# A graph network's second layer: the first head begun with a running maximum over 20 of 26 tiles, and rescaled at pair ten

**Trace summary.** How to read it: one execution, slowest core, us unless ns; L and a number is a source line. 1 busy time by engine, 2 the same in 40 slices (tenths; PEclk the granted TensorE clock), 3 DMA queues, 4 the chain that set the end, 5 groups by cost and what they waited for, 6 DMA issues and landing times.

```text
span 694.2 us, 9595 instructions; the slowest of 8 cores (684.4 to 694.2 us)
## 1 busy us (share of the span) xinstructions
PE 658.9 (95%) x3570; PEld 334.7 (48%) x3570; DVE 457.5 (66%) x795; ACT 360.4 (52%) x770; POOL 124.9 (18%) x152
## 2 busy tenths in 40 slices
PE   6897999699999989999999897999999999999998
PEld 2343444244444434444456744555555555555554
DVE  6996977666744474345634276997997798689141
ACT  5895985645666741313430326985755554655010
POOL 2462522622331600000000195000000000000000
PEclk9999999899999999999999997999999999999999
DMA  8995598888878734604650590120000000000001
GB/s 248 322 254 161 161 300 252 273 249 249 250 238 255 176 119 86 137 1 106 137 122 1 133 314 27 48 74 31 1 0 1 1 1 1 0 1 1 1 0 50
DMA packets 67454, 83.03 MB, mean 120 GB/s; under 512 B 28368, under 2 KB 35536, under 8 KB 67408
## 3 DMA queue, kind: packets, MB, share of 16 engines
q1 hardware_dynamic: 67408, 82.43, 42.2%
HBM read 75.27 MB, written 0.85 MB: 110 GB/s over the span
## 4 chain that ended last, share of the span: by engine, by line
PE 62%; DMA 16%; DVE 15%; ACT 3%; issue 3%; POOL 0%; SPq 0%; DVEq 0%; ACTq 0%; POOLq 0%
PE z_ps L1407 31%; PE z_ps L1265 19%; DMA m_reg<-adjT_in 14%; PE o_ps L1317 6%; PE o_ps L1478 4%; DVE bst L660 2%; DVE x_reg L684 1%; DVE m_reg L684 1%; DMA x_reg<-x_in 1%; PE z_ps L1478 1%; DVE x_reg L683 1%; DVE h_reg L665 1%; DVE own_reg L684 1%; DVE dot_junk L720 1%; DVE m_reg L712 1%
## 5 line engine op out<-in xcount | busy, mean ns | idle before, releaser
L1407 PE MATMUL z_ps<-s_reg,x_reg 128*128 128x416 f16 x1248 | 221.6, 339 | 2.2 <-ACT s_reg L1212 1.3
L1407 PEld LDWEIGHTS z_ps<-s_reg,x_reg 128*128 128x128 f16 x1248 | 121.4, 98 | 101.0 <-issue 3.7
L1265 PE MATMUL z_ps<-x_reg,h_reg 128*128 128x512 fp8e4 x496 | 111.9, 383 | 2.8 <-DVE m_reg L756 2.8
L1265 PE MATMUL z_ps<-m_reg,h_reg 128*128 128x512 fp8e4 (+1 forms) x576 | 109.4, 348 | 4.5 <-DVE m_reg L756 2.7
L1265 PE MATMUL z_ps<-own_reg,h_reg 128*128 128x512 fp8e4 x384 | 88.2, 387 | 12.2 <-DVE m_reg L756 6.4
L1265 PEld LDWEIGHTS z_ps<-m_reg,h_reg 128*128 128x128 f16 x576 | 55.7, 99 | 50.3 <-issue 8.3
L1265 PEld LDWEIGHTS z_ps<-x_reg,h_reg 128*128 128x128 f16 x496 | 48.5, 99 | 61.6 <-DVE m_reg L684 3.2
L1203 ACT ACTIVATE s_reg<-h_reg 128x832 f16<-128x832 f32 x51 | 46.0, 902 | 60.0 <-PE z_ps L1407 56.4
L1317 PE MATMUL o_ps<-m_reg 128*128 128x512 f16 x312 | 70.9, 379 | 0.0
L956 DVE SCALAR_TENSOR_TENSOR h_reg<-h_reg,m_reg 128x416 f32<-128x416 f32 x104 | 63.7, 651 | 9.8 <-ACT h_reg L1196 9.7
L1196 ACT ACTIVATE h_reg<-o_ps,m_reg 128x416 f32<-128x416 f32 x104 | 66.7, 697 | 0.7 <-PE o_ps L1392 0.6
(11 more groups left out here) (154 smaller groups left out, 725.4 us busy)
## 6 DMA issues: line engine op xcount, KB each, us to landing
m_reg<-adjT_in SPq DMA_DIRECT2D x78, 512.0 KB, 5.9
s_reg<-x_in SPq DMA_DIRECT2D x26, 256.0 KB, 3.1
x_reg<-x_in SPq DMA_DIRECT2D x12, 512.0 KB, 9.4
h_reg<-adjT_in SPq DMA_DIRECT2D x13, 416.0 KB, 10.3
s_reg<-W_in SPq DMA_DIRECT2D x20, 256.0 KB, 6.7
m_reg<-W_in SPq DMA_DIRECT2D x16, 256.0 KB, 2.5
m_reg<-adjT_in SPq DMA_DIRECT2D x13, 256.0 KB, 3.7
x_reg<-a_in SPq DMA_DIRECT2D x4, 512.0 KB, 6.5
```

Source lines behind the costliest of these rows:

```text
L1265: mm = nc.tensor.matmul(z_ps[:, k, 0:width(n)], h0[:, 2 * p + u, s, k * P:(k + 1) * P], a_buf(g)[:, u, 0:width(n)], start=p == 0 and u == ...
L1407: mm = nc.tensor.matmul(z_ps[:, k, 0:OWN], h1[:, 2 * p + u, hs, k * P:(k + 1) * P], hl_ring[:, q % HL_RING, ps, u], start=p == 0 and u == ...
```

**Timings so far.**

| | before |
|---|---|
| median of 3 runs | 745.37 us (701.14 to 771.74) |
| the profiled execution's own time | 696.1 us |
| its span, slowest core | 694.2 us (all cores 684.4 to 694.2) |
| busy TensorE / VectorE / ScalarE / GpSimd | 658.9 / 457.5 / 360.4 / 124.9 us |
| mean granted clock, slowest core | 0.980 |
| chain that ended last | PE 62%, DMA 16%, DVE 15%, ACT 3%, issue 3% |

**Reference program.**

```python
def _L0_gnn_ref(input_features, adj, W, b):
    A = (adj != 0).astype(input_features.dtype)
    hidden = input_features @ W + b
    deg = jnp.sum(A, axis=0)
    return A @ hidden / deg[:, None]

def _L1_gnn_ref(h, adj_mat, W, a):               # 4 heads, SLOPE = 0.01
    ht = (h @ W).reshape(N, N_HEADS, N_HIDDEN).transpose(1, 0, 2)
    src = jnp.einsum('hnd,hd->hn', ht, a_src)
    dst = jnp.einsum('hnd,hd->hn', ht, a_dst)
    e = jax.nn.leaky_relu(src[:, :, None] + dst[:, None, :], SLOPE) + adj_mat[None]
    att = jax.nn.softmax(e, axis=-1)
    return jnp.einsum('hij,hjd->hid', att, ht).mean(axis=0)

h = jnp.maximum(_layernorm(x, axis=-1), 0.0)     # x 3327x512, adj 3327x3327
x = x + _L0_gnn_ref(h, adj, L0_gnn_W, L0_gnn_b)
h = jnp.maximum(_layernorm(x, axis=-1), 0.0)
x = x + _L1_gnn_ref(h, adj, L1_gnn_W, L1_gnn_a)
```

**Patch.** The last group's scores no longer come before the first weight. A first maximum over tiles 0 to 19 of head 0 is taken while block 6 is summed; the own columns are loaded pair by pair as block 6 frees them, and four pairs of head 0 are weighed during the block, a fifth is begun. The scores of tiles 20 to 25 are taken between the first pairs' sums. Before pair ten, head 0's partial sums (in the four banks of PSUM) and its partial denominator are multiplied by a factor for each column, the exponential of the difference of the two shifts, and the rest of the head goes on with the full maximum. Tiles 24 and 25 are turned by DMA as the others are, not by TensorE; the warming matmuls between the layers are gone; the loads of W1 and their conversion start at pair 12 instead of pair 2; several buffers move.

```diff
...
 GROUPS1 = [(4, 8), (0, 4), (8, 12), (12, 16), (16, 20), (20, 24), (24, 26)]
-SUM1_STEP = [53, 57, 65, 69, 73, 81]
...
 TURN_RING = 4
-BY_DMA = NT - 2
+RUN_PAIRS = 10
+RUN_TILES = 2 * RUN_PAIRS
+E_STEP = STEPS - PAIRS + 1
+LATE_GROUP = 5
+LATE_TURN = 86
...
-    return 2 + c
+    return W1_FROM + c
...
+        def lows_at(s):
+            return [group_units(c) + s - at - 1 for c, at in enumerate(SUM1_STEP) if 0 <= s - at - 1 < IT]
+        def scored_at(s):
+            return [i for i in lows_at(s - 1 - TURN_LAG) if i < group_units(LATE_GROUP)]
...
+                def load_e(p):
+                    sp.wait_ge(a_pe, STEPS - PAIRS + p + 1)
+                    sp.dma_start(e_blk[:, 2 * p:2 * p + 2], adj_t[:, 2 * p:2 * p + 2, OWN0:OWN0 + OWN]
+                                 ).then_inc(e_in[p], 16)
...
                         if s == at - 2:
                             for i in range(group_units(c), group_units(c + 1)):
                                 load_x1(i)
-                                if i >= XL_RING:
-                                    turn_by_dma(i - XL_RING)
+                    if s >= E_STEP:
+                        load_e(s - E_STEP)
+                    if s == E_STEP + 1:
+                        for i in range(group_units(len(SUM1_STEP)), NT):
+                            load_x1(i)
+                    for i in lows_at(s):
+                        if i < group_units(LATE_GROUP):
+                            turn_by_dma(i)
+                    if LATE_TURN <= s < LATE_TURN + IT:
+                        turn_by_dma(group_units(LATE_GROUP) + s - LATE_TURN)
...
                         load_adj(g)
+                load_e(PAIRS - 1)
                 for i in range(group_units(len(SUM1_STEP)), NT):
-                    load_x1(i)
-                    turn_by_dma(i - XL_RING)
-                for i in range(NT - XL_RING, BY_DMA):
                     turn_by_dma(i)
-                for p in range(PAIRS):
-                    sp.wait_ge(a_pe, STEPS - PAIRS + p + 1)
-                    sp.dma_start(e_blk[:, 2 * p:2 * p + 2], adj_t[:, 2 * p:2 * p + 2, OWN0:OWN0 + OWN]
-                                 ).then_inc(e_in[p], 16)
...
+                def first_scores():
+                    own = slice(OWN0 // P, OWN0 // P + OT)
+                    first = slice(0, RUN_TILES)
+                    dve.wait_ge(scores, RUN_TILES)
+                    scores_out(((dst3[:, :, first], first, H, 0.0), (src3, own, 0, 0.0)), 0)
+                    dve.wait_ge(dot_done, 2 * W1_CHUNKS)
+                    nc.vector.tensor_reduce(run_max, dst3[:, 0, first], AX_X, ALU.max).then_inc(dm_ready, 1)
+                def first_row():
+                    dve.wait_ge(dm_ps, 1)
+                    nc.vector.tensor_reduce(run_row[0:1], o_ps[0:1, 2, 0:P], AX_X, ALU.max).then_inc(dm_sb, 1)
+                def first_args():
+                    dve.wait_ge(dall_ps, 1)
+                    dall = o_ps[:, 2, P:P + 1]
+                    link(dve, nc.vector.tensor_tensor(run_q, src3[:, 0], dall.broadcast_to((P, OT)), ALU.add))
+                    link(dve, nc.vector.scalar_tensor_tensor(out=run_lk, in0=run_q, scalar=SLOPE, in1=run_q,
+                                                             op0=ALU.mult, op1=ALU.max))
+                    nc.vector.scalar_tensor_tensor(out=run_c, in0=run_q, scalar=SLOPE, in1=run_lk,
+                                                   op0=ALU.mult, op1=ALU.subtract).then_inc(c_arg, 1)
+                    nc.vector.tensor_tensor(run_dn, dst3[:, 0, 0:RUN_TILES], dall.broadcast_to((P, RUN_TILES)),
+                                            ALU.subtract).then_inc(dn_done, 1)
+                def first_neg():
+                    dve.wait_ge(v_exp, 2)
+                    nc.vector.tensor_scalar(run_v[:, 2], run_v[:, 0], -1.0, None, ALU.mult).then_inc(v_neg, 1)
+                def all_scores():
+                    rest = slice(RUN_TILES, NT - 1)
+                    last = slice(NT - 1, NT)
+                    dve.wait_ge(scores, NT)
+                    scores_out(((dst3[:, :, rest], rest, H, 0.0), (dst3[:, :, last], last, H, neg_pad[:])), 4)
+                    nc.vector.tensor_reduce(dm_col[:], dst3, AX_X, ALU.max).then_inc(dm_ready, 1)
+                def all_row():
+                    dve.wait_ge(dm_ps, 2)
+                    nc.vector.tensor_reduce(dm_row[0:H], c_ps[0:H, 0:P], AX_X, ALU.max).then_inc(dm_sb, 1)
+                def all_args():
+                    dve.wait_ge(dall_ps, 2)
+                    dall = c_ps[:, P:P + H].rearrange("p (h o) -> p h o", o=1)
+                    link(dve, nc.vector.tensor_tensor(qq3, src3, dall.broadcast_to((P, H, OT)), ALU.add))
+                    link(dve, nc.vector.scalar_tensor_tensor(out=lk3, in0=qq3, scalar=SLOPE, in1=qq3,
+                                                             op0=ALU.mult, op1=ALU.max))
+                    nc.vector.scalar_tensor_tensor(out=cc3, in0=qq3, scalar=SLOPE, in1=lk3,
+                                                   op0=ALU.mult, op1=ALU.subtract).then_inc(c_arg, 1)
+                    nc.vector.tensor_tensor(run_f, run_lk, lk3[:, 0], ALU.subtract).then_inc(f_arg, 1)
+                    nc.vector.tensor_tensor(dn3, dst3, dall.broadcast_to((P, H, NT)), ALU.subtract).then_inc(dn_done, 1)
+                def all_neg():
+                    dve.wait_ge(v_exp, 4)
+                    nc.vector.tensor_scalar(vv4[:, 2], vv4[:, 0], -1.0, None, ALU.mult).then_inc(v_neg, 1)
...
+                        dve.wait_ge(v_exp, 2)
+                    if q == RUN_PAIRS:
+                        dve.wait_ge(v_exp, 4)
+                    for u in range(2):
+                        dve.wait_ge(t1_ready, 2 * q + u + 1)
+                        t = t_ring[:, q % T_RING, u]
...
+                        dve.wait_ge(acc_done, q)
+                        if q == RUN_PAIRS:
+                            dve.wait_ge(acc_scaled, 2)
+                        nc.vector.tensor_tensor(acc, acc, t_ring[:, q % T_RING], ALU.add).then_inc(acc_done, 1)
...
+                def rescale_acc():
+                    dve.wait_ge(f_sb, 1)
+                    dve.wait_ge(acc_done, RUN_PAIRS)
+                    for u in range(2):
+                        nc.vector.tensor_tensor(p_acc[:, 0, u], p_acc[:, 0, u], rinv[:], ALU.mult
+                                                ).then_inc(acc_scaled, 1)
+                def rescale_z(k):
+                    if k < KT - 1:
+                        dve.wait_ge(z_part, k + 1)
+                    else:
+                        dve.wait_ge(hl_free, RUN_PAIRS)
+                    nc.vector.tensor_tensor(z_raw[:, k], z_ps[:, k, 0:OWN], rinv[:], ALU.mult).then_inc(z_scaled, 1)
+                def add_rest(k):
+                    bank_done(dve, 0, k)
+                    dve.wait_ge(z_scaled, k + 1)
+                    nc.vector.tensor_tensor(z_raw[:, k], z_raw[:, k], z_ps[:, k, 0:OWN], ALU.add).then_inc(z_out, 1)
...
-                        for it in range(IT):
-                            pre((n - 1) * IT + it)
+                        pre((n - 1) * IT)
+                        first_row()
+                        pre((n - 1) * IT + 1)
+                        first_args()
+                        pre((n - 1) * IT + 2)
+                        pre((n - 1) * IT + 3)
+                        first_neg()
                     for c, at in enumerate(SUM1_STEP):
                         if s == at:
                             sums1(c)
...
                         degrees()
                     if s == DEG_STEP - 2:
...
+                    for i in lows_at(s):
+                        low1(i)
+                    if s == E_STEP + 4:
+                        weigh(0)
+                    if s == E_STEP + 7:
+                        weigh(1)
+                        low(0)
+                        accumulate(0)
+                    if s == E_STEP + 8:
+                        bias_last()
+                    if s == E_STEP + 9:
+                        weigh(2)
+                        low(1)
+                        accumulate(1)
+                    if s == E_STEP + 11:
+                        weigh(3)
+                        low(2)
+                        accumulate(2)
                 block_low(NB - 1)
-                bias_last()
                 c = len(GROUPS1) - 1
                 sums1(c)
+                weigh(4)
                 ln_scalars(dve, *GROUPS1[c], NG0 + c)
                 for i in range(group_units(c), NT):
...
+                                                   scalar=wsc, in1=w1_16[h][:, k, 0], op0=ALU.mult,
                                                    op1=ALU.subtract).then_inc(w1_lo, 1)
-                for q in range(H * PAIRS):
+                for q in range(FIRST_PAIRS + 1, RUN_PAIRS - 1):
+                    weigh(q)
+                    low(q - 1)
+                    if q == RUN_PAIRS - 2:
+                        all_row()
```

(130 more changed lines are left out.)

**Outcome.** New time over old: 1.007, so slower.

The changed kernel took 700.17 us (median of 20 runs) against 696.52 us (20 runs) for the kernel before: 1.007 of its time, with a 95% interval from 1.0047 to 1.0092. The profiled execution spans 697.5 us against 694.2.

The account below looks back on a forecast made before the run. TensorE was taken to bound layer 1's sums, at 4.25 us per pair against VectorE's 3.3, behind a 28.6 us gap. 28 + 2.4 - 10.5 - 2.5 - 3 = about 14.5 us, so 696.1 becomes 682 us, range 669 to 699.

Parts of the forecast that it names:

- the forecast's own terms: Whole kernel: 28 + 2.4 - 10.5 - 2.5 - 3 = about 14.5 us saved.
- the gap between the layers: Between layer 0's last projection and layer 1's sums: 28.6 us without needed TensorE work except scores and spreads, up to 28 removed.
- The wait for a turned tile: Inside block 6: TensorE's 2.4 us wait goes, since the late tiles' scores move behind the block.
- how late block 6's low halves come: End of block 6: VectorE's low halves, and the last projection, 9 to 12 us late, 10.5 in the sum.
- The stretch of 1.44: VectorE in block 6 beside GpSimd's subtractions: its 24 us of work stretched by about 1.4 to near 34 us.
- the other two terms: Up to block 6's end: some 24 us of VectorE work from the end of its projections, against 21 us of TensorE.
- rescaling and second maximum: Layer 1: rescaling four banks at pair ten, and the second maximum with its exponentials, stall TensorE for 3 us more.
- Spreads and small matmuls: TensorE: two extra spreads and the small matmuls add about 2.5 us.
- The way to the other side: VectorE falls 20 us behind in block 6, TensorE waits 15 us for second maximum and rescaling steps: about 703 us.

**Why the prediction was wrong.**

**The main cause.** The change was forecast to save 14.5 us; it made the kernel 0.7% slower (1.007 of its time; medians of 700.17 against 696.52 us). The sums of layer 1 do start right behind layer 0's last projection. But TensorE waits 19.7 us before that projection, for the low halves of block 6's sums, which VectorE makes only after the first pairs' weights, and while GpSimd's subtractions run beside it. In the kernel before no weights stood ahead of these low halves, and TensorE did not wait for them. With GpSimd's subtractions taken out of the changed kernel the wait was 7.7 us and the kernel took 687.9 us; with the weights moved behind the low halves 2.6 us and 688.0 us; with both no wait and 679.9 us, 0.975 of the kernel before.

Against the forecast's own terms, in the profiles: 9.2 us by this wait, 4.7 by the gap between the layers, 2.9 by the last projection with the scores behind it, 3.5 inside layer 1, less 1.4 that block 6 gained more than forecast. Together they turn the gain of 14.4 us, to which the forecast's terms add up, into a loss of 4.5.

**Right: what the change removes inside block 6.** The wait for a turned tile was forecast to go, 2.4 us; with the lower clock around it the block became 3.8 us shorter.

**Wrong: the size of the gap.** The forecast put 28.6 us between the last projection and layer 1's sums, and 28 into its sum. It had counted to 434.56 us, where the chain shows a long free run of sums. The first pair's 24 matmuls stood at 429.20, and a 0.96 us wait followed them. The gap was 23.3 us. That step alone took some 5 us of the forecast gain away. The start of a free run isn't the start of the work.

**Wrong: how late block 6's low halves come.** The forecast was 24 us of VectorE's work, stretched by 1.4 beside GpSimd to 34, against 21 us of TensorE, taken as 9 to 12 us late. Measured: 27.2 us without GpSimd, of which 5.9 us are waits for ScalarE, most of them for the late tiles' normalised rows; 39.2 us with GpSimd; 19.6 us of TensorE. The stretch of 1.44 was sized well as a mean (single weighings went from 0.6 to 1.4 us, subtractions from 1.02 to 1.88), the other two terms were 3.2 and 1.4 us off, and the difference of 13 us that the forecast's own numbers gave was taken as 9 to 12. The wait was 19.7 us, not 10.5.

**Missed: the clock behind the wait.** The forecast's sum has no term for it. In the changed kernel TensorE stood idle ahead of layer 0's last projection, the granted clock was 0.51 from 400 to 410 us, and the projection took 7.97 us instead of 5.34; with the subtractions out and the weights behind the low halves there was no wait, and it took 5.34 again.

**Sized low: rescaling and second maximum.** Forecast at 3 us of stalls. The second maximum and its exponentials stalled nothing that shows; VectorE's rescaling made TensorE wait 2.45 us for pair 11's weights, and the lower clock behind that cost 1.7 us more (48 matmuls in 10.29 us, not 8.60). With the rescaling alone left out of the changed kernel both were gone.

**Missed: W1's conversions.** Their start moved from pair 2 to pair 12, so they meet the normalising of head 0's mean on VectorE in head 1. A wait of 1.97 us and a slower clock followed. With the conversions moved away from those pairs, that wait was gone and layer 1's sums, from the first to the final products, took 232.9 us instead of 236.3; about 2 of these 3.4 us are the clock. The kernel before took 227.3. Spreads and small matmuls, forecast at 2.5 us, are in the 1.4 us that is left of these 9.0, net of 1.0 us of wait that the kernel before had there.

**The way to the other side** that was named beside the forecast, VectorE 20 us behind in the block for sharing with GpSimd, is what happened in its first half (19.7 us); its second half, 15 us of stalls at each step of the second maximum and the rescaling, did not happen.

**What to carry to other kernels.**

An engine that looks idle in a stretch (VectorE was busy 1.3 us of 10 near the end of block 6 in the kernel before) has room only for work that stands behind what others wait for in its queue: put new work after the conversions that release the next stage, not ahead of them. Before two elementwise engines are set to work in the same stretch, read from the trace what each costs beside the other, here 2.3 times for a weighing of VectorE's, 1.8 times for a subtraction, and 1.3 times for a subtraction of GpSimd's. And when work is moved forward, look at where what it displaced goes: the conversions that left head 0 stalled head 1.

**What the runs showed of the hardware.**

VectorE and GpSimd hold each other up, and by kind of operation. Beside GpSimd a VectorE operation on 4 columns with inputs in SBUF took up to 0.98 us instead of 0.16, so it lost up to 0.8 us, most of one subtraction of GpSimd (1.05 us alone); an operation with one input in PSUM (the last tiles' sums, 0.74 us) and the statistics (0.69 us) took the same with or without it. The Trainium skill's page "SBUF — State Buffer", section "SBUF: two separate sides", says that the two engines share one pair of ports as an exclusive lock held for a whole instruction, for VectorE's operations with two SBUF inputs (against a GpSimd operation that reads SBUF) or in a two-port mode. The traces agree: the small operations lose up to most of a GpSimd instruction each, and not a share of the rate.

TensorE's clock fell behind short waits too, but not always. On the eight cores of the changed kernel's profiled execution, the 48 matmuls behind a wait of 2.45 us took 10.3 us on six and 8.6 on two; behind one of 1.97 us 10.3 us on five and 8.6 on three. Such a wait cost either its own length or 1.7 us more, so a forecast has to carry both.
